# Local attention with softmax reciprocals in PSUM, keys turned between the output halves and copied by VectorE, an earlier second layer, and finer joins

## The chip, the cores and the metric

The kernel runs on one core of one Trainium2 chip. The metric is the device time of one execution in microseconds (us), here the median of three runs. The engines are named as in the profile: PE (TensorE, matrix products), PEld (its weight loads), DVE (VectorE), ACT (ScalarE), POOL (GpSimd) and SP (SyncE, which only issues DMAs here).

## The reference

Eight sequences of 512 tokens by 128 channels pass through two blocks, each followed by a residual sum and a layer norm. All arithmetic is fp32.

```python
x = layernorm(x + global_attention(x))       # 8 heads of 32, 2 key/value heads, gated output
x = layernorm(x + local_ffn(x))

def local_layer(x):                          # twice in local_ffn, with its own weights each time
    h = shift_token(x)
    q, k, v = split(h @ wqkv)                # 8 heads of 64 each
    q, k = l2norm(q) * q_scale, l2norm(k) * k_scale
    q, k = rotary_xpos(q, k)
    o = local_attention(q, k, v)             # windows of 64, each sees itself and the one before
    x = x + o @ wo
    h = layernorm(shift_token(x)) * g + b
    a, g = split(h @ w1 + b1)                # 341 + 341 columns
    return x + (a * gelu(g)) @ w2 + b2
```

## The kernel before, in words

The program has three parts in a row. Each of the five engines has its own program, written by hand in order, and they meet through counting semaphores (`wait_ge`, `then_inc`).

**Global attention** (`global_attention`) goes batch by batch through a software pipeline; about 390 us. Its start loads the constants on SP's queue: the first batch, the identity, the three projection weights, the gate weights, the rotary table, the output weights, and then all of x (2 MB) into `xtok`, which only the residual sum reads. PE waits for all seven constants and for POOL's memsets before its first product; DVE waits for the constants and for `xtok`.

**Join.** `windowed_ffn` is a generator on each engine. While the last batch of global attention drains (`drain` in each engine's part), calls of `advance(following_part)` let the generator run its next stretch. Before, a stretch is one whole tile step.

**Local attention** (in `windowed_ffn`) works on tiles of 128 tokens, 4 to a batch, 32 to a layer. `over_tiles` calls `step` for each tile: 8 tiles written out, a loop on the chip over the 6 middle batches (24 tiles), and 5 steps that drain the pipeline. A step handles several tiles at different stages; a stage with lag k works on the tile k behind. In PE's step the order is: the turn (transposition) of the keys of tile t-2 (`turn_k`, L1231), the projection to q and k of tile t (`project_qk`, L1199), the mask products and the scores of t-2 (`scores`, L1243 and L1253), the turns of the probabilities (L1269), the output projection of t-5 (L1294), the projection to v (L1210), the turn of the queries of t-1 (L1220) and the weighting of the values of t-4 (`weighted`, L1281: four head pairs of four small products each).

DVE's step: the square sums of t-1 (L1539), the reciprocals of the softmax sums of t-3 (L1559), the two divisions (L1565: 128x512 probabilities by the reciprocals, both in SBUF), the maxima of the scores of t-2 (L1544), the first rotary product of t (L1530), the exponentials' bias (L1553), the residual of t-5 (L1572), and the other two rotary products of t (L1534, L1532). The last of them releases POOL and the next projection.

ACT copies turned keys, turned queries and v out of PSUM (L1436, L1430, L1425), squares q and k (L1419), copies outputs and turned probabilities, and computes eight exponentials with their sums (L1443).

POOL adds the rotary halves of the queries (L1121) and of the keys (L1127), clamps the square sums (L1110), copies the next input tile (L1103), raises to the power -1/2 (L1115) and scales the keys (L1134). The scaled keys release PE's `turn_k`.

**FFN** (`ffn`) follows each layer's attention over the 8 batches: up projections (L1347), gelu on ACT (L1485), gating on DVE (L1617), down projections (L1356), and `put_x` (L1626). In the kernel before, the second layer's tile 0 begins after the last down projection.

PSUM has 8 banks; bank 5 holds in turn the turned keys (512 columns) and the output projection (128 columns).

## Time and profile before

| What | Value |
|---|---|
| median of 3 runs | 1142.57 us (1139.0 to 1147.74) |
| profiled execution, its own time | 1142.56 us |
| span of its records | 1140.8 us, so 1.8 us lie around it |
| PE / PEld / DVE busy | 91% / 55% / 79% of the span |
| ACT / POOL busy | 68% / 52% |

The page divides the span into 40 slices of 28.5 us. PE is busy at 80 to 99% throughout. DVE and POOL stand at 99% in the slices of the two local attentions (about 455 to 655 us and 800 to 1025 us), ACT at 90 to 99% where its numbers are highest. A busy share says only that an instruction was in flight: a stalled one counts too.

### The profile page before, as it was taken

What the parts mean: (1) busy time and instruction counts of PE and PEld (TensorE: products, weight loads), DVE (VectorE), ACT (ScalarE), POOL (GpSimd) and SP (SyncE); (2) the same over time, 40 slices, a digit from 0 to 9 for tenths busy, and PEclk for the clock granted to TensorE, in tenths of its full rate; (3) what the DMA queues carried; (4) which work ended last, traced back from release to release, by engine and by line L of the source; (5) the groups of instructions that cost most, each with busy time, mean ns of one, the idle gap of its engine ahead of it and who ended that gap; (6) DMA issues with size and microseconds to landing.
All of it is one profiled execution on the core that took longest, in us unless ns stands there. A gap on an engine that the chain in (4) does not pass through costs nothing.

```text
span 1140.8 us, 28265 instructions
## 1 busy us (share of the span) xinstructions
PE 1037.9 (91%) x8896; PEld 626.0 (55%) x8896; DVE 898.2 (79%) x1416; ACT 781.0 (68%) x2012; POOL 590.4 (52%) x541
## 2 busy tenths in 40 slices
PE   4799999999998887999999979996999999997995
PEld 2445454554553334766666665433666666666442
DVE  1658778787786667999999975656899999995785
ACT  2565666666655547999999983225999999996344
POOL 4001111011011177999999962107999999993222
PEclk8899999999999998999999999998999999999998
DMA  6000000000000010111111111001111111110001
GB/s 178 1 10 2 10 11 0 10 0 10 10 0 1 2 47 14 36 34 32 33 32 33 31 28 41 1 0 47 30 30 37 28 37 28 37 28 20 0 28 47
DMA packets 62067, 28.63 MB, mean 25 GB/s; under 512 B 41099, under 2 KB 52149, under 8 KB 62005
## 3 DMA queue, kind: packets, MB, share of 16 engines
q1 hardware_dynamic: 62004, 27.86, 11.4%
q8 instruction: 33, 0.54, 0.2%
q14 instruction: 30, 0.24, 0.1%
HBM read 8.82 MB, written 2.10 MB: 10 GB/s over the span
## 4 chain that ended last, share of the span: by engine, by line
PE 39%; DVE 29%; issue 18%; ACT 8%; DMA 2%; POOL 2%; DVEq 1%; SPq 1%; ACTq 0%; POOLq 0%
DVE b_probs L1565 10%; PE ps_b L1347 6%; PE ps_a L412 5%; DVE b_ss L1539 5%; PE ps_a L391 5%; PE ps_a L415 4%; ACT b_probs L1443 4%; DVE b_rc L1534 4%; PE ps_a L402 4%; PE ps_b L1356 4%; DVE a_nmax L712 3%; PE ps_a L378 2%; PE ps_b L1199 2%; PE ps_a L369 2%; ACT a_probs L600 2%
## 5 line engine op out<-in xcount | busy, mean ns | idle before, releaser
L1443 ACT ACTIVATE b_probs<-ps_b,b_bias,b_rn 128x128 f32<-128x128 f32 x512 | 226.6, 463 | 22.7 <-DVE b_bias L1553 22.7
L712 DVE TENSOR_REDUCE a_nmax<-ps_a 128x2 fp32r<-128x1024 f32 x128 | 156.1, 1220 | 84.3 <-PE ps_a L391 70.1
L600 ACT ACTIVATE a_probs<-ps_a 128x512 f32<-128x512 f32 x256 | 144.8, 600 | 98.2 <-PE ps_a L402 96.9
L1115 POOL TENSOR_TENSOR b_rn<-b_rn,b_mhalf 128x16 f32<-128x16 f32 x64 | 188.0, 2938 | 0.7 <-POOL b_rn L1110 0.7
L282 POOL TENSOR_TENSOR a_og<-a_outs,a_rden 128x512 f32<-128x512 f32 x16 | 20.5, 1279 | 245.1 <-DVE a_rden L759 245.1
L1565 DVE TENSOR_TENSOR b_probs<-b_probs,b_rden 128x512 f32<-128x512 f32 x128 | 141.4, 1145 | 2.2
L1199 PE MATMUL ps_b<-b_wqkv,b_hT 128*128 128x512 f32 x256 | 125.3, 613 | 4.3 <-DVE b_rs L1532 4.3
L402 PE MATMUL ps_a<-a_qT,a_kT 97*128 97x512 f32 x256 | 108.4, 464 | 4.1 <-ACT a_probs L600 2.8
L1443 ACT ACTIVATION_READ_ACCUMULATOR b_probs<-ps_b,b_bias,b_rn 128x1 f32 x512 | 106.8, 209 | 0.0
L1121 POOL TENSOR_TENSOR b_qk<-b_rc,b_rs 128x512 f32<-128x512 f32 x64 | 81.5, 1273 | 47.7 <-DVE b_rs L1532 46.6
L391 PE MATMUL ps_a<-a_kT,a_qT 96*128 96x512 f32 x256 | 91.8, 440 | 9.8 <-DVE a_nmax L712 8.3
L1127 POOL TENSOR_TENSOR b_qk<-b_rc,b_rs 128x512 f32<-128x512 f32 x64 | 98.7, 1542 | 0.0
L1347 PE MATMUL ps_b<-c_hg,c_w 128*128 128x512 f32 (+1 forms) x192 | 90.4, 595 | 4.1 <-issue 3.1
L1544 DVE TENSOR_REDUCE b_nmax<-ps_b 128x8 f32<-128x1024 f32 x64 | 78.1, 1220 | 17.9 <-PE ps_b L1253 17.9
L1450 ACT COPY b_pT<-ps_b 128x512 f32<-128x512 f32 x128 | 69.4, 590 | 27.5 <-PE ps_b L1269 27.5
L1485 ACT ACTIVATE c_gelu<-ps_b,c_cols 128x512 f32<-128x512 f32 (+1 forms) x48 | 32.9, 686 | 73.7 <-PE ps_b L1347 62.4
L1419 ACT ACTIVATE b_sq<-ps_b 128x1024 f32<-128x1024 f32 x64 | 67.6, 1057 | 21.5 <-PE ps_b L1199 21.5
L1534 DVE TENSOR_TENSOR b_rc<-ps_b,b_tab 128x1024 f32<-128x1024 f32 x64 | 78.3, 1223 | 1.7
L1539 DVE TENSOR_REDUCE b_ss<-b_sq 128x16 f32<-128x1024 f32 x64 | 77.3, 1208 | 0.0
L402 PEld LDWEIGHTS ps_a<-a_qT,a_kT 97*128 97x128 f32 x256 | 47.6, 190 | 53.7 <-ACT a_probs L600 24.8
L1269 PE MATMUL ps_b<-ident_sb,b_probs 128*128 128x128 f32 x512 | 71.4, 282 | 4.6 <-DVE b_probs L1565 4.6
L412 PE MATMUL ps_a<-a_probs,a_v 128*32 128x512 f32 x512 | 69.0, 611 | 5.6 <-ACT a_dens L606 4.7
(122 smaller groups left out, 2250.1 us busy)
## 6 DMA issues: line engine op xcount, KB each, us to landing
b_vmix<-b_v SPq DMA_DIRECT2D x128, 128.0 KB, 2.3
a_qT<-a_nmax SPq DMA_DIRECT2D x256, 0.5 KB, 2.0
a_xstage<-in_x SPq DMA_DIRECT2D x8, 256.0 KB, 2.9
out_x<-xtok SPq DMA_DIRECT2D x8, 256.0 KB, 2.3
b_wqkv<-in_wqkv SPq DMA_DIRECT2D x2, 768.0 KB, 5.5
c_w<-in_w SPq DMA_DIRECT2D x2, 341.0 KB
b_xpos<-in_xpos SPq DMA_DIRECT2D x1, 512.0 KB, 7.3
b_wo<-in_lwo SPq DMA_DIRECT2D x2, 256.0 KB, 5.6
```

Of the source, the lines that this page charges most:

```text
L391: last = pe.matmul(ps[:, S_BANK + t, :], queries, kT[p][0:SPLIT, h // G, :], start=True, stop=True)
L402: pe.matmul(ps[:, ST_BANK + i % NST, :], kT[p][0:SPLIT + 1, h // G, t * P:(t + 1) * P], qT[0:SPLIT + 1, h, :], start=True, stop=True).then ...
L412: pe.matmul(ps[D * j:D * (j + 1), O_BANK, :], v[:, g, t, :], probs[:, g, j, t, :], start=(t == 0), stop=(t == TT - 1))
L600: act.activation(probs[:, h // G, h % G, t, :], ps[:, ST_BANK + i % NST, :], ACT.Exp, scale=SM_SCALE).then_inc(exp_ready.sem, 1)
L712: dve.tensor_reduce(nmax[:, h, 2 * half:2 * half + 2], ps[:, S_BANK:S_BANK + 2, :], AX_X, ALU.max, negate=True).then_inc(max_ready.sem, 1)
L1115: pool.tensor_tensor(rn[:, t, :], rn[:, t, :], mhalf[:], ALU.pow).then_inc(rn_link.sem, 1)
L1199: last = pe.matmul(ps[:, QK_BANK + j, :], hT[:, t, :], wqkv[:, j * INNER:(j + 1) * INNER], start=True, stop=True)
L1347: pe.matmul(ps[0:m, up_bank(n, i, a), :], w1[:, a * HID + i * P:a * HID + i * P + m], hg[:, n % 2], start=True, stop=True).then_inc(up_don ...
L1443: act.activation(probs[:, t % 2, e, :], ps[:, S_BANK + r, a * P:(a + 1) * P], ACT.Exp, scale=rn[:, t, h:h + 1], bias=bias[:, t % 2, e:e + ...
L1534: dve.tensor_tensor(c, x, cos, ALU.mult).then_inc(rot_ready.sem, 1)
L1539: dve.tensor_reduce(ss[:, t, :], sq[:, t % 2, :].rearrange("p (h d) -> p h d", d=LD), AX_X, ALU.add).then_inc(ss_ready.sem, 1)
L1565: dve.tensor_tensor(x, x, rden[:, t % 2, heads, :].to_broadcast([P, PAIRS, P]), ALU.mult).then_inc(p_ready[r].sem, 1)
```

## The change

1. **Reciprocals in PSUM.** `rden` is no longer an SBUF tensor of two buffers but 8 columns of PSUM bank 5, behind the first 128. The division then has one operand in SBUF and one in PSUM. Waits keep the bank's users apart.
2. **Keys.** The turn of the keys moves from the head of PE's step to the middle of the weighting of the step before (two head pairs, the turn, two head pairs). The copy of the turned keys moves from ACT to the head of DVE's step.
3. **Masks apart.** The mask products no longer wait for the turned queries and keys; the scores proper do.
4. **Second layer.** At the last batch of the first layer's FFN, `begin` runs the second layer's step 0: on PE its projections stand ahead of the last up projection, on ACT its squares ahead of the last gelu, on DVE its rotary products behind the last gating and ahead of the last `put_x`.
5. **Finer join.** PE's, POOL's, ACT's and DVE's steps yield twice each, and the drain of global attention hands out these stretches in other numbers.
6. **Start.** The projection weights are issued on ACT's queue. PE waits for the identity alone, then for the weights, then for the rest. DVE no longer waits for `xtok` at its start but at the end of its first head. ACT runs a small tanh first.

```diff
-        sp.dma_start(ident[:], io["ident"]).then_inc(consts_in, 16)
-        sp.dma_start(wqkv[:, 0:H * D], io["wq"][:, 0:H * D]).then_inc(consts_in, 16)
-        sp.dma_start(wqkv[:, H * D:NQK], io["wk"]).then_inc(consts_in, 16)
-        sp.dma_start(wqkv[:, NQK:NQKV], io["wv"]).then_inc(consts_in, 16)
+        sp.dma_start(ident[:], io["ident"]).then_inc(ident_in, 16)
...
     def tensor(pe, following_part):
-        pe.wait_ge(consts_in, CONSTS)
-        pe.wait_ge(consts_set, SETS)
+        pe.wait_ge(ident_in, 16)
...
+            advance(following_part, 2)
+            weighted(n, p, 1, 0, HEAD_BANK)
+            weighted(n, p, 1, 1, HEAD_BANK)
+            pe.wait_ge(xs_ready.sem, xs_ready.at(n - 1, 2))
+            advance(following_part, 2)
+            weighted(n, p, 1, 2, HEAD_BANK)
+            weighted(n, p, 1, 3, HEAD_BANK)
+            pe.wait_ge(outs_ready.sem, outs_ready.at(n, 2 * KV))
+            advance(following_part, 2)
+            out_project(n, HEAD_BANK)
+            advance(following_part, 2)
+            turn_result(n, HEAD_BANK)
             advance(following_part)
...
+        act.dma_start(wqkv[:, 0:H * D], io["wq"][:, 0:H * D]).then_inc(wqkv_in, 16)
...
+        act.activation(tanh[:, 0:D], ones32[:], ACT.Tanh)
...
         dve.wait_ge(consts_in, CONSTS)
-        dve.wait_ge(xtok_in, 16)
-        dve.wait_ge(consts_set, SETS)
...
-    rden = sb("b_rden", [P, 2, LH, 1])
+    rden = ps[:, BANK["k"], P:P + LH].rearrange("p (h o) -> p h o", o=1)
...
+    def begin(l, step):
+        for _ in step(l * B, 0, 0, lambda lag: lag <= 0):
+            pass
...
         def scores(n, t):
-            pe.wait_ge(qT_ready.sem, qT_ready.tile(n, t, 1))
-            pe.wait_ge(kT_ready.sem, kT_ready.tile(n, t, 1))
...
+            pe.wait_ge(qT_ready.sem, qT_ready.tile(n, t, 1))
+            pe.wait_ge(kT_ready.sem, kT_ready.tile(n, t, 1))
+            pe.sem_inc(passed, 1)
...
         def step(n, b, t, there):
-            if there(K_LAG):
-                turn_k(*back(n, t, K_LAG), there)
...
+            yield
             if there(PV_LAG):
-                weighted(*back(n, t, PV_LAG))
+                weighted(*back(n, t, PV_LAG), range(PAIRS // 2))
+            yield
+            if there(K_LAG):
+                turn_k(*back(n, t, K_LAG), there)
+            if there(PV_LAG):
+                weighted(*back(n, t, PV_LAG), range(PAIRS // 2, PAIRS))
...
+            if b == B - 1 and not final:
+                pe.wait_ge(bw_loaded.sem, bw_loaded.at((n + 1) // B, BW))
...
+                begin((n + 1) // B, step)
             up(n, b, 2)
...
+        def keep_kT(n, t):
+            dve.wait_ge(k_turned.sem, k_turned.tile(n, t, 1))
+            dve.wait_ge(s_done.sem, s_done.tile(n, t - 3, 1))
...
+            dve.tensor_copy(out, ps[:, BANK["k"], :].rearrange("p (a e d) -> p a e d", e=2, d=W)).then_inc(kT_ready.sem, 1)
...
-            dve.reciprocal(rden[:, t % 2, :, 0], den[:, t % 2, :]).then_inc(rden_ready.sem, 1)
+            dve.reciprocal(rden[:, :, 0], den[:, t % 2, :]).then_inc(rden_ready.sem, 1)
...
         def step(n, b, t, there):
+            if there(KT_LAG):
+                keep_kT(*back(n, t, KT_LAG))
             if there(SUM_LAG):
                 square_sums(*back(n, t, SUM_LAG))
```

PE's order in the loop over tiles, before: the turned keys (L1231) stand after the whole weighting (L1281).

```order
L1220 MATMUL ps_b<-ident_sb,b_qk 128x128 x4
...
L1281 MATMUL ps_b<-b_pT,b_vmix 64x64 x2
L1281 MATMUL ps_b<-b_pT,b_v 64x64 x2
...
L1231 MATMUL ps_b<-ident_sb,b_qk 128x128 x4
...
L1199 MATMUL ps_b<-b_wqkv,b_hT 128x512 x2
...
L1243 MATMUL ps_b<-b_maskb,b_identb 64x512 x4
L1253 MATMUL ps_b<-b_kT,b_qT 64x128 x16
```

The same engine and place in the changed kernel, where L1301 is the weighting, L1250 the turn of the keys, L1215 the projection, L1260 the masks and L1273 the scores.

```order
L1301 MATMUL ps_b<-b_pT,b_vmix 64x64 x2
L1301 MATMUL ps_b<-b_pT,b_v 64x64 x2
...
L1250 MATMUL ps_b<-ident_sb,b_qk 128x128 x4
L1301 MATMUL ps_b<-b_pT,b_vmix 64x64 x2
L1301 MATMUL ps_b<-b_pT,b_v 64x64 x2
...
L1215 MATMUL ps_b<-b_wqkv,b_hT 128x512 x2
...
L1260 MATMUL ps_b<-b_maskb,b_identb 64x512 x4
L1262 ISA
L1273 MATMUL ps_b<-b_kT,b_qT 64x128 x16
```

Half of the weighting now stands between the turn of the keys and the next projection, and semaphore work (L1262) between masks and scores in the first of the loop's four tiles.

DVE's order at the head of a tile step in the loop, before.

```order
L1539 TENSOR_REDUCE b_ss<-b_sq 128x16
...
L1559 RECIPROCAL b_rden<-b_den 128x8
...
L1565 TENSOR_TENSOR b_probs<-b_probs,b_rden 128x512 x2
...
L1544 TENSOR_REDUCE b_nmax<-ps_b 128x8
```

The same in the changed kernel.

```order
L1590 COPY b_kT<-ps_b 128x4x2x64
...
L1569 TENSOR_REDUCE b_ss<-b_sq 128x16
...
L1598 RECIPROCAL ps_b<-b_den 128x8
...
L1604 TENSOR_TENSOR b_probs<-b_probs,ps_b 128x512 x2
L1574 TENSOR_REDUCE b_nmax<-ps_b 128x8
```

One copy is added ahead of everything else, and the divisions read the reciprocals from PSUM.

PE's order at the end of the first layer's FFN, before.

```order
L1347 MATMUL ps_b<-c_hg,c_w 85x512 x2
L1356 MATMUL ps_b<-c_mid,c_w 128x512 x3
L1199 MATMUL ps_b<-b_wqkv,b_hT 128x512 x2
L1210 MATMUL ps_b<-b_wqkv,b_hT 128x512
L1199 MATMUL ps_b<-b_wqkv,b_hT 128x512 x2
```

The same in the changed kernel, where L1226 is the projection to v, L1375 the up and L1384 the down projection.

```order
L1215 MATMUL ps_b<-b_wqkv,b_hT 128x512 x2
L1226 MATMUL ps_b<-b_wqkv,b_hT 128x512
L1375 MATMUL ps_b<-c_hg,c_w 85x512 x2
L1384 MATMUL ps_b<-c_mid,c_w 128x512 x3
L1215 MATMUL ps_b<-b_wqkv,b_hT 128x512 x2
```

The projections of the second layer's tile 0 have moved ahead of four products of the FFN.

## Rows read from the trace of the kernel before

**Rows 1.** Timeline of PE, one loop tile: start us, duration us, what, idle before.

```profile
585.34 1.88 PE L1199 MATMUL ps_b<-b_wqkv,b_hT 128*128 128x512 f32 x4
...
591.59 0.34 PE L1281 MATMUL ps_b<-b_pT,b_vmix 128*64 128x64 f32 x4
...
592.46 0.29 PE L1281 MATMUL ps_b<-b_pT,b_v 128*64 128x64 f32 x4
593.02 0.66 PE L1231 MATMUL ps_b<-ident_sb,b_qk 128*128 128x128 f32 x4 [0.27 <-POOL b_qk L1134]
593.51 1.88 PE L1199 MATMUL ps_b<-b_wqkv,b_hT 128*128 128x512 f32 x4
```

**Rows 2.** Timeline of DVE, the same tile.

```profile
584.76 1.21 DVE L1539 TENSOR_REDUCE b_ss<-b_sq 128x16 f32<-128x1024 f32 x1
...
586.23 2.37 DVE L1565 TENSOR_TENSOR b_probs<-b_probs,b_rden 128x512 f32<-128x512 f32 x2
588.52 1.22 DVE L1544 TENSOR_REDUCE b_nmax<-ps_b 128x8 f32<-128x1024 f32 x1
...
592.29 0.68 DVE L1532 TENSOR_TENSOR b_rs<-ps_b,b_tab 128x512 f32<-128x512 f32 x1
592.89 1.21 DVE L1539 TENSOR_REDUCE b_ss<-b_sq 128x16 f32<-128x1024 f32 x1
```

**Rows 3.** Timeline of POOL, the same tile.

```profile
585.01 1.27 POOL L1121 TENSOR_TENSOR b_qk<-b_rc,b_rs 128x512 f32<-128x512 f32 x1 [0.21 <-DVE b_rs L1532]
586.23 1.81 POOL L1127 TENSOR_TENSOR b_qk<-b_rc,b_rs 128x512 f32<-128x512 f32 x1
...
588.91 2.93 POOL L1115 TENSOR_TENSOR b_rn<-b_rn,b_mhalf 128x16 f32<-128x16 f32 x1
591.92 1.04 POOL L1134 TENSOR_TENSOR b_qk<-b_qk,b_rn 128x512 f32<-128x512 f32 x1
```

**Rows 4.** Timeline of POOL, start of the second layer, no division running.

```profile
781.82 1.26 POOL L1127 TENSOR_TENSOR b_qk<-b_rc,b_rs 128x512 f32<-128x512 f32 x1
...
783.50 2.93 POOL L1115 TENSOR_TENSOR b_rn<-b_rn,b_mhalf 128x16 f32<-128x16 f32 x1
```

**Rows 5.** All divisions (L1565): durations min/median/max in ns, first and last start.

```profile
L1565 DVE TENSOR_TENSOR b_probs<-b_probs,b_rden x128: 677/693/1771, 423.2 to 1043.3; 128x512 f32<-128x512 f32 x128
```

**Rows 6.** Timeline of PE, weighting followed by the keys' turn without a wait.

```profile
445.82 0.29 PE L1281 MATMUL ps_b<-b_pT,b_v 128*64 128x64 f32 x4
446.04 0.66 PE L1231 MATMUL ps_b<-ident_sb,b_qk 128*128 128x128 f32 x4
```

**Rows 7.** Timeline of all engines at the start.

```profile
2.47 0.49 SPq L224 DMA_DIRECT2D ident_sb<-in_ident  x1
...
7.76 1.11 PE L365 MATMUL ps_a<-ident_sb,a_xstage 128*128 128x128 f32 x4 [7.76 <-DMA a_wo<-in_wo]
8.96 1.28 ACT L578 ACT_TABLE_LOAD   x1 [8.96 <-PE ps_a L365]
...
15.18 0.48 ACT L581 COPY a_qkv<-ps_a 128x384 f32<-128x384 f32 x1 [0.17 <-PE ps_a L369]
...
17.40 0.49 DVE L722 TENSOR_TENSOR a_rot<-a_qkv,a_rope 128x320 f32<-128x320 f32 x1 [17.40 <-DMA xtok<-in_x]
```

**Rows 8.** DMA issues at the start: size and median us from issue to landing.

```profile
ident_sb<-in_ident SPq DMA_DIRECT2D x1, 64.0 KB, 2.6
```

**Rows 9.** Timeline of DVE and PE in the join.

```profile
431.43 3.02 DVE L779 TENSOR_SCALAR a_y<-a_y,a_mv,a_rstd 128x128 f32<-128x128 f32 x4
...
434.50 1.11 PE L430 MATMUL ps_a<-ident_sb,a_y 128*128 128x128 f32 x4 [4.78 <-DVE a_y L779]
```

**Rows 10.** Timeline of PE and DVE, end of the first FFN and start of layer 2.

```profile
763.32 1.92 PE L1347 MATMUL ps_b<-c_hg,c_w 128*85 128x512 f32 x4 [0.99 <-issue]
...
765.35 0.75 DVE L1617 SCALAR_TENSOR_TENSOR c_mid<-ps_b,c_cols,c_gelu 85x512 f32<-85x512 f32 x1
...
772.79 0.68 DVE L1532 TENSOR_TENSOR b_rs<-ps_b,b_tab 128x512 f32<-128x512 f32 x1
```

More of the change, by code:

```diff
@@ L95, with advance @@
 Early = namedtuple("Early", "load prepare")
-def advance(program):
-    next(program, None)
+def advance(program, stretches=1):
+    for _ in range(stretches):
+        next(program, None)
 def global_attention(nc, io, sems, memory, xtok, xs, ident):
@@ L177, in global_attention @@
     mhalf = sb("a_mhalf", [P, TT])
+    ident_in = sems.enter_context(nc.semaphore("ident_in"))
+    wqkv_in = sems.enter_context(nc.semaphore("wqkv_in"))
     consts_in = sems.enter_context(nc.semaphore("consts_in"))
@@ L1223, in turn_k @@
         def turn_k(n, t, there):
-            if there(OUT_LAG + 1):
-                pe.wait_ge(x_added.sem, x_added.tile(n, t + K_LAG - OUT_LAG - 1, 2))
+            if there(OUT_LAG):
+                pe.wait_ge(x_added.sem, x_added.tile(n, t + K_LAG - OUT_LAG, 2))
             else:
                 pe.wait_ge(kT_ready.sem, kT_ready.tile(n, t - 1, 1))
+            if there(DIV_LAG) and not there(OUT_LAG):
+                for r in range(2):
+                    pe.wait_ge(p_ready[r].sem, p_ready[r].tile(n, t + K_LAG - DIV_LAG, 1))
             pe.wait_ge(k_link.sem, k_link.tile(n, t, 2))
@@ L1277, in weighted @@
             pe.wait_ge(oT_ready.sem, oT_ready.tile(n, t - 1, 1))
-            for a in range(PAIRS):
+            for a in pairs:
                 for c, values in ((0, vmix), (1, v)):
@@ L1283, in weighted @@
                                          start=True, stop=True)
-            last.then_inc(pv_done.sem, 1)
+            if PAIRS - 1 in pairs:
+                last.then_inc(pv_done.sem, 1)
         def out_project(n, t, there):
-            if there(K_LAG):
-                pe.wait_ge(kT_ready.sem, kT_ready.tile(n, t + OUT_LAG - K_LAG, 1))
+            if there(KT_LAG):
+                pe.wait_ge(kT_ready.sem, kT_ready.tile(n, t + OUT_LAG - KT_LAG, 1))
             else:
                 pe.wait_ge(x_added.sem, x_added.tile(n, t - 1, 2))
+            if there(DIV_LAG):
+                for r in range(2):
+                    pe.wait_ge(p_ready[r].sem, p_ready[r].tile(n, t + OUT_LAG - DIV_LAG, 1))
             pe.wait_ge(oT_ready.sem, oT_ready.tile(n, t, 1))
@@ L1406, in tensor @@
             pe.sem_inc(passed, 1)
-            yield from over_tiles(pe, l, step, between)
+            yield from over_tiles(pe, l, step, between, True)
             pe.wait_ge(cw_loaded.sem, cw_loaded.at(l, CW))
@@ L1430, in keep_qT @@
             act.copy(qT[:, t % 2].rearrange("p a q -> p (a q)"), ps[:, BANK["q"], :]).then_inc(qT_ready.sem, 1)
-        def keep_kT(n, t):
-            act.wait_ge(k_turned.sem, k_turned.tile(n, t, 1))
-            act.wait_ge(s_done.sem, s_done.tile(n, t - 3, 1))
-            out = kT[:, :, 0:2 * TT * W].rearrange("p a (e t d) -> p a e t d", e=2, t=TT)[:, :, :, t, :]
-            act.copy(out, ps[:, BANK["k"], :].rearrange("p (a e d) -> p a e d", e=2, d=W)).then_inc(kT_ready.sem, 1)
         def exponentials(n, t, r):
@@ L1457, in step @@
         def step(n, b, t, there):
-            if there(K_LAG):
-                keep_kT(*back(n, t, K_LAG))
             if there(Q_LAG + 1):
@@ L1499, in ffn @@
                 scale_h(n + 1)
+            if b == B - 1 and not final:
+                begin((n + 1) // B, step)
             gelus(n, 2)
@@ L1505, in scalar @@
             n0 = l * B
-            yield from over_tiles(act, l, step)
+            yield from over_tiles(act, l, step, begun=True)
             act.wait_ge(cw_loaded.sem, cw_loaded.at(l, CW))
@@ L1574, in step @@
         def step(n, b, t, there):
+            if there(KT_LAG):
+                keep_kT(*back(n, t, KT_LAG))
             if there(SUM_LAG):
@@ L1577, in step @@
             if there(DIV_LAG):
-                reciprocals(*back(n, t, DIV_LAG))
+                reciprocals(*back(n, t, DIV_LAG), there)
                 divide(*back(n, t, DIV_LAG), 1)
                 divide(*back(n, t, DIV_LAG), 0)
+            yield
             if there(MAX_LAG):
@@ L1653, in ffn @@
             gated(n, 2)
+            if b == B - 1 and not final:
+                dve.wait_ge(tab_ready.sem, tab_ready.at((n + 1) // B, 6))
+                dve.sem_inc(passed, 1)
+                begin((n + 1) // B, step)
             if final and b > 0:
@@ L1669, in vector @@
             dve.sem_inc(passed, 1)
-            yield from over_tiles(dve, l, step, between)
+            yield from over_tiles(dve, l, step, between, True)
             for b in range(B):
```

72 lines of the change are left out of this document (40 added, 32 removed).

## The prediction

> **What bounds the kernel now.** I read the page first: in the slices of the two local attentions PE, DVE and POOL are all busy at 99% or close to it, so the busy shares cannot say which of them sets the pace. I then read the timeline of one loop tile, engine by engine, and looked for the loop of dependencies that closes on itself. A tile takes 8.13 us: DVE's square sums start at 584.76 and again at 592.89 [rows 2].
>
> DVE never waits in this tile, but part of its 8.13 us is stalled work. Its two divisions take 2.37 us together, 2.29 from start to start, while the quickest division of the whole run took 677 ns and the median one 693, against 1771 for the longest [rows 5]. The long ones are those that run beside POOL's additions and clamps: POOL's addition of the keys takes 1.81 us next to them [rows 3] and 1.26 where no division runs [rows 4]. From that addition to the power POOL needs 588.91 - 586.23 = 2.68 us beside the divisions [rows 3] and 783.50 - 781.82 = 1.68 us without them [rows 4]. So the two engines hold each other up: 1.00 us a tile on POOL, 2.29 - 1.20 = 1.09 on DVE.
>
> The second thing to see is a loop over two tiles. DVE's last rotary product ends at 592.29 + 0.68 = 592.97 (the one before, 8.13 earlier, at 584.84). POOL's additions start 0.16 after it, at 585.01 [rows 3], and the scaled keys let PE turn them at 593.02 [rows 1], 8.01 later; PE waited 0.27 for them. The turn takes 0.49, then comes the projection at 593.51 [rows 1]. From a projection (585.34) to DVE's maxima of that step (588.52) are 3.18 us, and from the maxima to the end of the last rotary product 592.97 - 588.52 = 4.45 [rows 1, 2]. The sum is 0.16 + 8.01 + 0.49 + 3.18 + 4.45 = 16.29 for two tiles, 8.14 for one, which is the measured pace. The kernel is therefore bound by two things at once, by DVE's stalled row and by this loop. A change has to loosen both.
>
> **The change, part by part: reciprocals and keys.** If the division reads its reciprocals from PSUM, it takes one operand from SBUF. DVE's rotary products already are of that form (one operand in PSUM, one in SBUF): 0.68 us for 512 columns, 0.60 from start to start (592.29 to 592.89 [rows 2]). I take 0.60 for each division, 1.20 for both. The bounds are 0.60 and the present 1.15. The copy of the keys reads 512 columns from PSUM, and the nearest row is the same rotary product: 0.60 more on DVE. DVE's own work is then 8.13 - 1.09 + 0.60 = 7.64 us a tile. ACT loses that copy, and ACT had waits anyway: no gain of its own.
>
> The Trainium skill ("SBUF — State Buffer", section "Who interferes with whom") says that a DVE instruction with two SBUF inputs and a POOL instruction that reads SBUF exclude each other for the whole instruction. By that rule both stalls vanish, 1.00 on POOL and 1.09 on DVE; by the rule's opposite (a stall from something else) none would. The two durations in the rows agree with the rule. The skill's "VectorE: DVE Perf Modes", section on the TRN2 errata, gives a VectorE read of PSUM 62 cycles more than one of SBUF. By it each division would be about 0.06 us dearer; the rows show no such difference (0.68 from PSUM, 0.69 from SBUF).
>
> The two-tile loop loses POOL's 1.00, so keys are ready 7.01 after its start. But the loop gains work: between the turn of the keys and the next projection now stands half of the weighting. The whole weighting runs from 591.59 to 592.46 + 0.12 [rows 1], about 1.0, so half is 0.50. PE's array also changes its tiling twice more a tile. One such change without a wait can be read where the last group of small products starts at 445.82 and the turn at 446.04 [rows 6]: 0.22 where groups follow each other at 0.12, so 0.10 for the change back, and I add 0.05 for the change there. The loop is 0.16 + 7.01 + 0.49 + 0.05 + 0.50 + 0.10 + 3.18 + 4.45 = 15.94, or 7.97 a tile.
>
> PE's own row: from the projection to the end of the weighting 592.58 - 585.34 = 7.24, change back 0.10, turn 0.49, and the two extra changes 0.15: 7.98. The new copy makes DVE wait for the turned keys: 0.16 + 7.01 + 0.66 (the turn to its end) + 0.06 + 0.60 (copy) + 1.23 + 0.24 + 1.20 + 4.45 = 15.61 for two tiles, 7.81 for one. Behind that copy every DVE instruction of the step is queued, and PE's scores wait for it; it is not the longest loop. So what is late next is PE itself. I take 7.97. The 48 tiles of the two loops give 48 x (8.13 - 7.97) = 7.7 us. The ends: with no cost for the changes of tiling 7.85 a tile (13 us), with twice their cost 8.13 (nothing). The tiles outside the loops wait for latencies and I give them nothing.
>
> **Masks apart.** In a steady tile the scores' keys and queries are there before PE comes to the masks, so the part is worth nothing; the semaphore work between masks and scores may cost a few hundredths of a microsecond, which is within the ends above.
>
> **Start.** PE's first product waited until 7.76 for seven constants [rows 7]. The identity's DMA was issued at 2.47 and needed about 2.6 [rows 8], so it is there at 5.1: 2.7 earlier. ACT's table load of 1.28 us [rows 7] stands on the path from PE's turn to the first copy; with the early tanh it is done before: another 1.3. The last projection was copied by 15.18 + 0.48 = 15.66 [rows 7], now about 11.7. DVE began at 17.40 because of `xtok`, now at 11.7: 5.7 us earlier, and the chain into the first scores follows it. The low end is 3 (late weights from ACT's queue, or a PE that runs slower in a shorter run-up), the high end 6.
>
> **Join.** PE stood 4.78 us before the turn of the last result at 434.50, because DVE normalised it only at 431.43 [rows 9], behind a tile's maxima, bias and three rotary products. Now only the first half of a step lies ahead of it. Followed through the new stretches, the normalisation comes near 425 and the fourth tile's projection some 4 us sooner. Against it stands POOL: it now does the first keys' and the second keys' work ahead of the gated product of the second group, which can come some 2.4 us late. I take 4; ends 0 and 6.
>
> **Second layer.** The first rotary products of layer 2 ended at 772.79 + 0.68 = 773.47 [rows 10]. Now the projections of 1.82 and 0.86 us stand ahead of the up projection at 763.32, of which 0.99 was idle [rows 10]. So the FFN's end moves 1.7 later, and the last gating ends near 765.35 + 0.75 + 1.7 = 767.8 instead of 766.1. Behind it three rotary products of 0.60, 1.14 and 0.68 end near 770.2, and the chain of layer 2 starts 3.3 us earlier. `put_x` of the last batch slips behind them, for which nobody waits soon. I take 3.3; ends 1 and 5.
>
> **Sum.** 7.7 + 5.7 + 4.0 + 3.3 = 20.7 us. The profiled execution took 1142.56 us (span 1140.8 plus 1.8 around it), and the median of the runs is 1142.57, so nothing has to be converted: 1142.6 - 20.7 = 1121.9.
>
> **The rivals.**
> *PE takes the loop's gain.* If each change of tiling costs 0.17 (the difference between a small product's 0.29 duration and the 0.12 pitch, [rows 1]) and not 0.10, and the wait between masks and scores adds 0.05 a tile, PE's row is 7.24 + 0.17 + 0.49 + 0.34 + 0.05 = 8.29 at worst; with 0.10 and 0.15 as above and the same 0.05 it is 8.03. In the middle, at 8.15, the loops give nothing: 1142.6 - 13.0 = 1129.6 (at 8.29 they would lose 7.7, 1137). For it speaks that PE idles only 0.27 us in a tile; against it that rows 6 show 0.10. The Trainium skill ("TensorEngine Tiling (Array Packing)", section Key Properties) says that a change of tiling mode drains TensorE; by that rule this is the rival that happens, and rows 6 bear out a part of it only.
>
> *The stalls have another cause.* If the division does not get shorter in PSUM, DVE's row is 8.13 + 0.60 = 8.73, POOL keeps its 8.01, and the loops lose 48 x 0.60 = 29 us: 1142.6 - 13.0 + 28.8 = 1158. The place is the divisions, and it decides for slower once DVE's row is over 8.13 + 13.0/48 = 8.40, that is, when the divisions lose less than 0.33 of the 1.09. Against it speak rows 3 to 5.
>
> *The joins give little.* The loops go as forecast, but the chain in the join goes over POOL, and the start is held by the weights: 7.7 + 3 + 0 + 2 = 12.7, so 1130.
>
> *Loosened more.* Changes of tiling cost nothing and the tiles at the layers' edges gain as well: 13 + 5.7 + 5 + 4 = 28, so 1115.
>
> **How the numbers follow.** Forecast 0.50, PE takes the gain 0.20, joins give little 0.10, loosened more 0.16, other cause of the stalls 0.04. A measurement of this kernel can tell about 1% (11.4 us) from no change, so the border to "no change" is at 1131.1. The forecast and the last rival lie below it but for a small tail; of the two rivals near 1130 about a half. That makes 0.84 faster, 0.12 the same, 0.04 slower. The range leaves out the stall rival and the tails: 1111 to 1131.
>
> **What would show it.** In the changed profile: divisions of 0.68 us each and none near 1.7; POOL's addition of the keys at 1.26 everywhere; tiles of 7.97 us; a wait of DVE in front of the copy of the keys; DVE's first instruction near 11.7; layer 2's first rotary products about 3 us earlier against the last up projection before them. The forecast is wrong if the tiles still take 8.1 us (the loop is then PE's or goes through a wait that I did not see), or if divisions over 1 us remain.

## The result, and the profile after

The changed kernel took 1127.98 us (median of 6 runs, 1126.56 to 1129.15) against 1141.87 of the kernel before (6 runs beside it): a ratio of 0.9874, 95% interval 0.985 to 0.9898, so 13.9 us less. The prediction was 1121.9, within 1111 to 1131. The profiled execution took 1127.86 us, its span 1126.0.

The page of the changed kernel, busy time by engine, and the shares of the chain that ended last:

```profile
PE 1048.3 (93%) x8896; PEld 628.6 (56%) x8896; DVE 880.9 (78%) x1480; ACT 753.6 (67%) x1949; POOL 536.8 (48%) x541
...
PE 74%; DVE 9%; issue 7%; POOL 4%; ACT 3%; DMA 1%; SPq 0%; DVEq 0%; ACTq 0%; POOLq 0%
```

The chain that ended last now lies on PE for 74% of the span (39% before, with 29% on DVE), which points to PE as the engine that sets the pace of the loops. PE's timeline of one loop tile, which answers to [rows 1] (start, duration, then line, operation and tile):

```profile
576.47 1.98 PE L1215 MATMUL ps_b<-b_wqkv,b_hT 128*128 128x512 f32 x4
...
582.81 0.34 PE L1301 MATMUL ps_b<-b_pT,b_vmix 128*64 128x64 f32 x4
582.98 0.29 PE L1301 MATMUL ps_b<-b_pT,b_v 128*64 128x64 f32 x4
583.10 0.29 PE L1301 MATMUL ps_b<-b_pT,b_vmix 128*64 128x64 f32 x4
583.21 0.29 PE L1301 MATMUL ps_b<-b_pT,b_v 128*64 128x64 f32 x4
583.43 0.66 PE L1250 MATMUL ps_b<-ident_sb,b_qk 128*128 128x128 f32 x4
584.02 0.34 PE L1301 MATMUL ps_b<-b_pT,b_vmix 128*64 128x64 f32 x4
...
584.42 0.29 PE L1301 MATMUL ps_b<-b_pT,b_v 128*64 128x64 f32 x4
584.63 1.98 PE L1215 MATMUL ps_b<-b_wqkv,b_hT 128*128 128x512 f32 x4
```

The tile takes 584.63 - 576.47 = 8.16 us, and no row carries a wait. Before, tiles took 8.15 in the mean of the loop (471.11 to 658.66, 23 tiles); the prediction's 8.13 is one tile of it. DVE and POOL in the same tile, answering to [rows 2, 3]:

```profile
578.02 1.29 DVE L1604 TENSOR_TENSOR b_probs<-b_probs,ps_b 128x512 f32<-128x512 f32 x2
579.75 1.22 DVE L1574 TENSOR_REDUCE b_nmax<-ps_b 128x8 f32<-128x1024 f32 x1 [0.44 <-PE ps_b L1273]
```
```profile
576.20 1.28 POOL L1135 TENSOR_TENSOR b_qk<-b_rc,b_rs 128x512 f32<-128x512 f32 x1 [1.17 <-DVE b_rs L1562]
```

The two divisions take 1.29 us (2.37 before), and DVE waits 0.44 for the scores where it never waited. POOL is idle 1.17 before its first addition. So the stalls went as forecast, and the loops gained nothing from it. The time came from elsewhere. Here are the moments of the two profiled executions at which the same work starts on PE:

| start on PE, us | before | after | shift | gained since the last line |
|---|---|---|---|---|
| first projection of layer 1 | 396.85 | 391.25 | -5.6 | 5.6: the start |
| projection of tile 4 | 437.80 | 428.49 | -9.3 | 3.7: the join |
| last projection of layer 1's loop | 658.66 | 649.91 | -8.75 | -0.55: the loop |
| first up product of its FFN | 694.11 | 682.56 | -11.55 | 2.8: the last tiles of the layer |
| layer 2, projection of tile 4 | 798.19 | 784.16 | -14.0 | 2.5: FFN and early step |
| last projection of layer 2's loop | 1018.40 | 1005.02 | -13.4 | -0.65: the loop |
| first up product of the last FFN | 1052.51 | 1037.65 | -14.9 | 1.5: the last tiles |

The two stretches with the loops (27 tiles each, from tile 4 on) lost 1.2 us; the start, the joins and the ends of the layers gave 16.1. A good part of what the ends gave is the granted clock of TensorE and not the change: see the paragraph on the clock behind the experiments.

### The profile page after: what moved, and what is told of

Its sections match the earlier page's. It is cut to its first block, busy times and chain, and to the rows that moved or that the text cites. A ratio compares the mean times of both kernels' runs of the same rounds, so it can differ in the third digit from the quotient of the medians.

```text
span 1126.0 us, 28473 instructions
## 1 busy us (share of the span) xinstructions
PE 1048.3 (93%) x8896; PEld 628.6 (56%) x8896; DVE 880.9 (78%) x1480; ACT 753.6 (67%) x1949; POOL 536.8 (48%) x541
## 4 chain that ended last, share of the span: by engine, by line
PE 74%; DVE 9%; issue 7%; POOL 4%; ACT 3%; DMA 1%; SPq 0%; DVEq 0%; ACTq 0%; POOLq 0%
PE ps_b L1215 10%; PE ps_b L1301 6%; PE ps_b L1375 6%; PE ps_a L410 5%; PE ps_b L1289 5%; PE ps_a L389 5%; PE ps_b L1273 4%; PE ps_b L1318 4%; PE ps_a L413 4%; PE ps_a L400 4%; PE ps_b L1226 4%; PE ps_b L1384 3%; PE ps_b L1250 3%; DVE a_nmax L717 3%; PE ps_a L376 2%
## 5 line engine op out<-in xcount | busy, mean ns | idle before, releaser
L1215 PE MATMUL ps_b<-b_wqkv,b_hT 128*128 128x512 f32 x256 | 130.2, 632 | 4.7 <-DVE b_rs L1562 2.6
L1135 POOL TENSOR_TENSOR b_qk<-b_rc,b_rs 128x512 f32<-128x512 f32 x64 | 81.3, 1271 | 95.6 <-DVE b_rs L1562 91.6
L1375 PE MATMUL ps_b<-c_hg,c_w 128*128 128x512 f32 (+1 forms) x192 | 90.4, 595 | 3.1 <-issue 2.1
L1604 DVE TENSOR_TENSOR b_probs<-b_probs,ps_b 128x512 f32<-128x512 f32 x128 | 82.2, 684 | 2.2
L1141 POOL TENSOR_TENSOR b_qk<-b_rc,b_rs 128x512 f32<-128x512 f32 x64 | 81.4, 1272 | 0.0
```

What stands on the lines that cost most here:

```text
L1141: pool.tensor_tensor(qk[:, p, 1, :], rc[:, p, 1, :], rs[:, p, 1, :], ALU.add).then_inc(k_link.sem, 1)
L1215: last = pe.matmul(ps[:, QK_BANK + j, :], hT[:, t, :], wqkv[:, j * INNER:(j + 1) * INNER], start=True, stop=True)
L1375: pe.matmul(ps[0:m, up_bank(n, i, a), :], w1[:, a * HID + i * P:a * HID + i * P + m], hg[:, n % 2], start=True, stop=True).then_inc(up_don ...
L1604: dve.tensor_tensor(x, x, rden[:, heads, :].to_broadcast([P, PAIRS, P]), ALU.mult).then_inc(p_ready[r].sem, 1)
```

## Experiments on the loops

**The keys turned behind the weighting.** PE's weighting is one stretch again:

```diff
                 weighted(*back(n, t, PV_LAG), range(PAIRS // 2))
             yield
-            if there(K_LAG):
-                turn_k(*back(n, t, K_LAG), there)
             if there(PV_LAG):
                 weighted(*back(n, t, PV_LAG), range(PAIRS // 2, PAIRS))
+            if there(K_LAG):
+                turn_k(*back(n, t, K_LAG), there)
```

> The changed kernel, only PE's turn of the keys moved from between the two halves of the weighting to behind the second half, so that the weighting is one stretch of 64-wide tiles again. Theory (PE's row sets the pace of the changed loop, and each change back from the weighting's tiling costs about 0.20 us, 0.10 as a gap and 0.10 in a longer first instruction): a tile takes 8.16 - 0.20 = 7.96 us, the 48 loop tiles give 9.6 us, so about 1118 us. The two-tile loop over the keys would be 7.13 + 0.59 + 3.28 + 4.44 = 15.4, or 7.7 a tile, and must not bind. Rival (the keys are the limit: the changed loop stays near 8.16 whatever the tiling does, since they are now turned about 0.6 us later on PE): 1128 us or a few more. Second rival (DVE, which now waits for the turned keys before their copy): over 8.16 a tile, slower than 1128.

Measured: 1112.5 us, ratio 0.9753 (0.9734 to 0.9772), 15.5 less than the changed kernel by the medians. PE's timeline and the copy of the keys on DVE in this run:

```profile
576.62 0.34 PE L1301 MATMUL ps_b<-b_pT,b_vmix 128*64 128x64 f32 x4
...
577.48 0.29 PE L1301 MATMUL ps_b<-b_pT,b_v 128*64 128x64 f32 x4
577.70 0.66 PE L1250 MATMUL ps_b<-ident_sb,b_qk 128*128 128x128 f32 x4
578.19 1.95 PE L1215 MATMUL ps_b<-b_wqkv,b_hT 128*128 128x512 f32 x4
580.07 0.41 PE L1260 MATMUL ps_b<-b_maskb,b_identb 64*64 64x512 bf16 x4
```
```profile
578.48 0.69 DVE L1590 COPY b_kT<-ps_b 128x512 f32<-128x512 f32 x1 [0.38 <-PE ps_b L1250]
```

Ten tiles take 641.00 - 562.49 = 78.51 us: 7.85 each. The rows say where one break cost 0.3. The weighting takes 577.70 - 576.62 = 1.08 against 0.62 + 0.61 in two pieces (0.15); the turn 0.49 against 0.59, because the change into the small tiles lay behind it (0.10); the projection 1.88 to the masks against 1.92 (0.04). DVE waits for the turned keys, as forecast, and nobody waits for DVE. Theory holds, and both rivals (keys, DVE) fall; only the size (0.20) was low.

**One more break.** To check the price in the other direction:

```diff
             if there(K_LAG):
-                turn_k(*back(n, t, K_LAG), there)
+                turn_k(*back(n, t, K_LAG), there, range(PAIRS // 2))
             if there(PV_LAG):
-                weighted(*back(n, t, PV_LAG), range(PAIRS // 2, PAIRS))
+                weighted(*back(n, t, PV_LAG), range(PAIRS // 2, PAIRS - 1))
+            if there(K_LAG):
+                turn_k(*back(n, t, K_LAG), there, range(PAIRS // 2, PAIRS))
+            if there(PV_LAG):
+                weighted(*back(n, t, PV_LAG), range(PAIRS - 1, PAIRS))
```

> The changed kernel with one more break in the weighting: two transposes of the keys after pairs 0 and 1, two more after pair 2, then pair 3. The work is the same. Theory (a change of tiling there and back costs about 0.20 us and PE never waits): tiles of 8.16 + 0.20 = 8.36 us, 48 x 0.20 = 9.6 us slower than the changed kernel, about 1138. Rival (what PE lost in the changed loop is not in the changes of tiling but in the waits for semaphores around them): 8.16 to 8.2, about 1128 to 1130.

Measured: 1144.73 us, ratio 1.0035 (1.0019 to 1.0051), 16.7 more than the changed kernel by the medians. The tile takes 8.46 (573.16 to 581.62). Around one half of the keys' turn in this run:

```profile
580.12 0.44 PE L1250 MATMUL ps_b<-ident_sb,b_qk 128*128 128x128 f32 x2
580.48 0.34 PE L1302 MATMUL ps_b<-b_pT,b_vmix 128*64 128x64 f32 x4
```

No break 7.85, one 8.16, two 8.46: about 0.30 us each, and the work is the same in all three. The rival (waits around the breaks) falls: no row of PE in this tile carries a wait, and the gaps stand where the tiling changes. The theory's direction holds, its price of 0.20 is too low. The rule that the prediction weighed (the Trainium skill, "TensorEngine Tiling (Array Packing)", Key Properties: a change of tiling mode drains TensorE) agrees with these runs, and the price is theirs.

**Reciprocals back in SBUF.**

```diff
-    rden = ps[:, BANK["k"], P:P + LH].rearrange("p (h o) -> p h o", o=1)
+    rden = sb("b_rden", [P, 2, LH, 1])
```

> The changed kernel with the reciprocals back in SBUF, all else as it is. Theory (two operands in SBUF make the division and POOL's additions hold each other up): divisions of about 1.2 us in the mean, DVE's row 8.16 - 0.44 + 1.09 = 8.81 us a tile, POOL's keys 1.0 later; with 48 tiles 0.65 x 48 = 31 us slower than the changed kernel, about 1159. Rival (the stalls had another cause that the change removed as well, such as the order of the keys): divisions stay near 0.68 and the time near 1128.

Measured: 1150.65 us, ratio 1.007 (1.0051 to 1.0089), 22.7 more than the changed kernel by the medians (the theory said 31); tiles alternate between about 8.3 and 8.65, 8.48 in the mean. Groups of instructions of this run (after the bar: busy us and mean ns of one; then idle time before them), then PE's turn of the keys:

```profile
L1604 DVE TENSOR_TENSOR b_probs<-b_probs,b_rden 128x512 f32<-128x512 f32 x128 | 96.9, 796 | 2.2
```
```profile
L1124 POOL TENSOR_SCALAR b_rn<-b_ss 128x16 f32<-128x16 f32 x64 | 41.5, 649 | 4.6 <-DVE b_ss L1569 3.9
L1117 POOL COPY b_hT<-xs 128x128 f32 (+1 forms) x64 | 40.6, 635 | 2.4 <-issue 2.4
```
```profile
575.76 0.65 PE L1250 MATMUL ps_b<-ident_sb,b_qk 128*128 128x128 f32 x4 [0.44 <-POOL b_qk L1148]
```

The same two groups of the changed kernel, and its divisions:

```profile
L1604 DVE TENSOR_TENSOR b_probs<-b_probs,ps_b 128x512 f32<-128x512 f32 x128 | 82.2, 684 | 2.2
```
```profile
L1117 POOL COPY b_hT<-xs 128x128 f32 (+1 forms) x64 | 18.7, 293 | 2.4 <-issue 2.4
L1124 POOL TENSOR_SCALAR b_rn<-b_ss 128x16 f32<-128x16 f32 x64 | 16.2, 253 | 3.4 <-DVE b_ss L1569 3.2
```

The theory has the cause right and who pays wrong. In the new order the divisions lie beside POOL's short clamp and copy. Now these wait (649 and 635 ns against 253 and 293), 0.74 us a tile on POOL, and the divisions lose only 0.11 each. The keys come late, and PE waits for them. In these rows the delay falls on whoever comes second. Where a pair of divisions starts at 569.80, inside a key addition (569.12 to 570.39), the addition keeps its 1.27 us and the pair takes 1.74; the clamp behind it takes 0.69. The mean duration of one engine's instructions doesn't measure the whole.

**Reciprocals in PSUM alone, in the kernel before.** The waits on `p_ready`, also added to `out_project`, and the one on `kT_ready` keep the bank in order.

```diff
-    rden = sb("b_rden", [P, 2, LH, 1])
+    rden = ps[:, BANK["k"], P:P + LH].rearrange("p (h o) -> p h o", o=1)
...
+            if there(DIV_LAG + 1):
+                for r in range(2):
+                    pe.wait_ge(p_ready[r].sem, p_ready[r].tile(n, t + K_LAG - DIV_LAG - 1, 1))
             pe.wait_ge(k_link.sem, k_link.tile(n, t, 2))
...
+            if there(K_LAG):
+                dve.wait_ge(kT_ready.sem, kT_ready.tile(n, t + DIV_LAG - K_LAG, 1))
```

> The kernel before with one part of the change alone: reciprocals in PSUM (in the bank of the keys and outputs, with the waits that keep that bank in order). Theory (stalls gone, DVE's row 8.13 - 1.09 = 7.04, the two-tile loop 15.3 or 7.6 a tile, PE's own row 7.24 + 0.20 + 0.49 = 7.93 with one unbroken weighting): PE sets the pace at 7.93, 48 x 0.20 = 9.6 us less than before, about 1133. Rival (the added waits of that bank, PE's projection of the output and the turn of the keys behind the divisions, or ACT's copy of the keys, bind in place of the stalls): 8.0 to 8.2 a tile, 1136 to 1145.

Measured: 1143.52 us, ratio 1.0019 (1.0005 to 1.0033). The divisions take 683 ns each, yet the tile takes 8.11 (560.33 to 657.59, twelve tiles). This refutes the theory; what came is its rival, in which ACT's copies bind in place of the stalls, and the rows show how. PE and ACT of this run:

```profile
578.64 0.41 PE L1246 MATMUL ps_b<-b_maskb,b_identb 64*64 64x512 bf16 x4 [0.22 <-ACT b_qT L1436]
```
```profile
577.30 0.61 ACT L1442 COPY b_kT<-ps_b 128x512 f32<-128x512 f32 x1
577.77 0.64 ACT L1436 COPY b_qT<-ps_b 128x512 f32<-128x512 f32 x1
```

PE waits for ACT's copy of the queries, and the masks start 0.23 after its end (577.77 + 0.64 = 578.41). ACT in turn was in its exponentials, which wait for the bias, which waits for these scores: a ring over a single tile. From the masks (578.64) it is 1.35 to the maxima (579.99), 1.74 to the bias (581.73) and 0.19 to the exponentials (581.92); these take 3.48 (573.82 to 577.30 in the tile before), and from their end over both copies to the next masks it is 578.64 - 577.30 = 1.34. The sum is 8.10. Was it there before the change? ACT and PE of the kernel before, for the tile of [rows 1]:

```profile
586.29 0.63 ACT L1430 COPY b_qT<-ps_b 128x512 f32<-128x512 f32 x1
```
```profile
587.16 0.41 PE L1243 MATMUL ps_b<-b_maskb,b_identb 64*64 64x512 bf16 x4
```

The copy ends at 586.92, the masks start 0.24 later: nearly the same distance as where PE waits. The kernel before had a third limit with next to no slack (8.11 in a tile of 8.15), which no wait in the rows of this tile shows. That the waits added for the bank hold the tile is ruled out by the next run, which has them too.

**That, and the masks apart.** The kernel before with both:

```diff
-            pe.wait_ge(qT_ready.sem, qT_ready.tile(n, t, 1))
-            pe.wait_ge(kT_ready.sem, kT_ready.tile(n, t, 1))
             for r in range(2):
                 pe.wait_ge(exp_ready[r].sem, exp_ready[r].tile(n, t - 1, PAIRS))
             pe.sem_inc(passed, 1)
...
+            pe.wait_ge(qT_ready.sem, qT_ready.tile(n, t, 1))
+            pe.wait_ge(kT_ready.sem, kT_ready.tile(n, t, 1))
+            pe.sem_inc(passed, 1)
             even, odd = t * W, TT * W + t * W
```

> The kernel before with the reciprocals in PSUM (as in the run of that part alone) and the masks apart, so that PE's masks don't wait for ACT's copies of the queries. Theory (with the reciprocals alone the pace is a ring of 8.11 us over one tile: masks and scores, maxima, rotary product and bias, eight exponentials, ACT's copies of keys and queries, masks again; the masks are 0.24 us of it): 8.11 - 0.24 = 7.87 us a tile, as good as PE's own row of 7.85 with an unbroken weighting; 48 x 0.24 = 11.5 us less than that run, about 1132. Rival (the ring goes through something else, such as the reciprocals behind ACT's copy of the keys): 8.1 a tile, 1143.

Measured: 1126.39 us, ratio 0.9871 (0.9849 to 0.9892), with tiles of 7.86 (565.66 to 652.09, eleven tiles). PE in this run:

```profile
580.84 0.66 PE L1234 MATMUL ps_b<-ident_sb,b_qk 128*128 128x128 f32 x4
581.33 1.88 PE L1199 MATMUL ps_b<-b_wqkv,b_hT 128*128 128x512 f32 x4
583.14 0.41 PE L1244 MATMUL ps_b<-b_maskb,b_identb 64*64 64x512 bf16 x4
```
```profile
582.55 0.63 ACT L1437 COPY b_qT<-ps_b 128x512 f32<-128x512 f32 x1
```

The masks start at 583.14 while the copy of the queries still runs (to 583.18). Two parts of the change, without a new start or join, give as much as the whole change did: 17.1 us less than the reciprocals alone by the medians, 0.25 x 48 = 12 of it in the loops. The theory of the ring holds (7.86 against 7.87), and the rival with 8.1 falls, but the time is 5.6 below the 1132 expected. Some of that lies in the tiles at the layers' ends (from the last projection to the first up product 33.9 us here, 35.7 with the reciprocals alone), where the granted clock differed too: 0.95 here, 0.90 there.

**The masks alone.** The same diff without the reciprocals:

> The kernel before with the masks apart and nothing else; the reciprocals stay in SBUF. Theory (before, VectorE's row with its stalled divisions is 8.13 us and the loop over the keys 8.14, and the masks are in neither): nothing is gained in the loops, 1142 within 3 us. Rival (the ring through ACT's copies is the true limit before, too, and the stalled divisions only fill VectorE's waits): 7.9 a tile, 1130.

Measured: 1139.83 us, ratio 0.9988 (0.9977 to 0.9999), tiles of 8.09 in the first loop and 8.14 in the second, divisions still 1123 ns. The theory holds, and the rival (7.9 a tile) falls. Each part alone gives next to nothing, both together 15.8 us by the medians: that is what limits of nearly one length look like.

**Two ways out of the ring.** On the version with the keys turned last, first the masks back behind their waits, with VectorE copying the keys; then the masks apart, with `keep_kT` back on ACT:

```diff
             for r in range(2):
                 pe.wait_ge(exp_ready[r].sem, exp_ready[r].tile(n, t - 1, PAIRS))
+            pe.wait_ge(qT_ready.sem, qT_ready.tile(n, t, 1))
+            pe.wait_ge(kT_ready.sem, kT_ready.tile(n, t, 1))
```
```diff
         def step(n, b, t, there):
+            if there(KT_LAG):
+                keep_kT(*back(n, t, KT_LAG))
             if there(Q_LAG + 1):
                 keep_qT(*back(n, t, Q_LAG + 1))
```

> The version with the keys turned behind the whole weighting (1112.5 us), with the masks behind the waits for queries and keys again, while VectorE still copies the keys. Theory (the ring over one tile is 8.11 us with ACT's copy of the keys and the masks behind it; without that copy it is 0.47 shorter, 7.64, so the masks need not be apart): PE's row of 7.85 stays the pace, within 2 us of 1112.5. Rival (the masks apart are what loosens the tile, whoever copies the keys): 8.0 to 8.1 a tile, 1120 to 1125.

> The version with the keys turned behind the whole weighting (1112.5 us), with the copy of the keys given back to ACT, the masks apart. Theory (with the masks apart the ring is 8.11 - 0.24 = 7.87 us, just PE's row of 7.85, as in the kernel before with reciprocals in PSUM and masks apart): within 2 us of 1112.5. Rival (ACT, which has all its copies again, holds up the joins or the layers' ends, where VectorE would be free): 1116 to 1120. If DVE's free time counts instead: 1109.

Measured: 1114.73 us (0.9765, 0.9753 to 0.9778) with tiles of 7.85, and 1111.07 us (0.9725, 0.9708 to 0.9743) with tiles of 7.83. Either edit opens the ring alone, and in the middle of either loop (500 to 620 and 850 to 980 us) PE waits for nothing: it sets the pace in both. The first is 2.2 above 1112.5, just outside its theory's 2 us, and far from its rival's 1120; the second agrees with its theory. The second is the fastest version found, 30.7 us below the kernel before by the medians: the change without its copy on VectorE and without the keys in the midst of the weighting. Its lead on the version with the keys last (1112.5) is within the intervals, so the copy on VectorE is not shown to bring anything on top of the masks apart, nor to cost anything.

## Experiments on the start and the joins

Each takes one part out of the changed kernel: the early step of layer 2 (all three `begin` blocks), the new start (ACT's queue, split waits, early tanh), the finer join (one yield a step, old counts). One place of each:

```diff
-            if b == B - 1 and not final:
-                begin((n + 1) // B, step)
```
```diff
-        act.dma_start(wqkv[:, 0:H * D], io["wq"][:, 0:H * D]).then_inc(wqkv_in, 16)
...
-        pe.wait_ge(ident_in, 16)
+        pe.wait_ge(consts_in, CONSTS)
+        pe.wait_ge(consts_set, SETS)
```
```diff
                 turn_q(*back(n, t, Q_LAG), there)
-            yield
...
-            advance(following_part, 4)
+            advance(following_part, 2)
             gated(n, 1)
```

> The changed kernel without the early first step of layer 2: it starts behind the FFN of layer 1, as before. Theory (the term of the prediction, 3.3 us, and the trace of the changed kernel, where layer 2's first rotary products come 3.7 us earlier against the FFN): 3.3 to 3.7 us more than the changed kernel, about 1131.5, with the first rotary products of layer 2 some 3.5 us later against the first up product of the FFN. Rival (the early step only displaces the last part of the FFN, and the second tile of layer 2 waits elsewhere): within 1 us of 1128. The shift at the second tile of layer 2 read in the traces is only 3.1 us, so 3 is as good a number.

> The changed kernel with the old start: all weights from SP's queue, PE, DVE and ACT waiting for all constants, no early tanh. Theory (the term of 5.7 us, and 5.6 read at the first projection of layer 1): about 5.6 us more than the changed kernel, 1133.6, with DVE's first instruction near 17.4. Rival (part of what the start wins is lost again in the global attention, so less comes back): 2 to 4 us more, 1130 to 1132.

> The changed kernel with the coarse join of before: one stretch a step, the old counts of stretches. Theory (the term of 4.0 us; 3.6 read at tile 4's projection): 3.6 to 4 us more than the changed kernel, about 1132, with the normalisation of the last result behind the maxima, bias and rotary products again. Rival (the chain in the join goes over POOL, whose keys now come ahead of the gated product, so that the finer join gives little): within 1 us of 1128.

| taken out | time, us | ratio to before | interval | more than the change |
|---|---|---|---|---|
| early step | 1129.59 | 0.9892 | 0.9873 to 0.991 | 2.1 |
| start | 1131.31 | 0.9908 | 0.9892 to 0.9923 | 3.9 |
| join | 1131.66 | 0.9906 | 0.9888 to 0.9924 | 3.7 |

(The last column is the difference of the ratios to 0.9874, times 1142; with intervals of 0.2% each these are known to some 3 us.) The time of the old start lies in its rival's range, not its theory's (its profiled execution took 1133.43, as the theory says); that of the early step between its theory's and its rival's. The traces are sharper. First the normalisation of the last result on DVE and its turn on PE, with the old join and then in the changed kernel:

```profile
427.76 1.12 PE L428 MATMUL ps_a<-ident_sb,a_y 128*128 128x128 f32 x4 [5.67 <-DVE a_y L782]
```
```profile
422.96 1.11 DVE L784 TENSOR_SCALAR a_y<-a_y,a_mv,a_rstd 128x128 f32<-128x128 f32 x4
```
```profile
424.38 0.60 PE L428 MATMUL ps_a<-ident_sb,a_y 128*128 128x128 f32 x4
...
427.61 1.09 PE L1250 MATMUL ps_b<-ident_sb,b_qk 128*128 128x128 f32 x4 [2.62 <-POOL b_qk L1148]
```

The wait of [rows 9] is back with the old join and gone with the new one, where PE waits 2.62 for POOL's keys instead. From the first projection of layer 1 to that of tile 4 it is 431.06 - 390.14 = 40.92 us with the old join and 428.49 - 391.25 = 37.24 in the changed kernel, so 3.7 is the join's worth. Then DVE's first instruction, with the old start and in the changed kernel:

```profile
17.24 0.49 DVE L724 TENSOR_TENSOR a_rot<-a_qkv,a_rope 128x320 f32<-128x320 f32 x1 [17.24 <-ACT a_qkv L585]
```
```profile
12.40 0.49 DVE L727 TENSOR_TENSOR a_rot<-a_qkv,a_rope 128x320 f32<-128x320 f32 x1 [12.40 <-ACT a_qkv L586]
```

4.8 earlier here, and the first projection of layer 1 comes at 391.25 instead of 396.58: 5.3. The moment varies by itself: in the eight profiled kernels with the new start it comes at 390.1 to 392.4, in the five with the old one at 395.2 to 396.9. Without the early step, the first rotary products of layer 2 end at 761.72 + 0.68 = 762.40, in the changed kernel at 758.24, 3.7 apart once the 0.5 is taken off by which that FFN started later:

```profile
761.72 0.68 DVE L1554 TENSOR_TENSOR b_rs<-ps_b,b_tab 128x512 f32<-128x512 f32 x1
```
```profile
757.56 0.68 DVE L1562 TENSOR_TENSOR b_rs<-ps_b,b_tab 128x512 f32<-128x512 f32 x1
```

By tile 4 (787.30 against 784.16) 2.6 of it is left. So in the traces the join gives what its theory says and the start nearly so, and the early step somewhat less than its theory's 3.3 to 3.7 by tile 4; the rival under which the join gives nothing falls. By the times alone, the start and the early step remain open between theory and rival.

**The granted clock in the joins and ends.** In the loops of all these profiles the granted clock is 1.00 (2.4 GHz). In the joins and ends, behind waits of PE, it falls in some executions to 0.50 (1.2 GHz) for a few microseconds, and in others, behind the same wait in the same code, it doesn't. This is the end of layer 1 in the changed kernel and then with the old join:

```profile
673.90 0.63 PE L1289 MATMUL ps_b<-ident_sb,b_probs 128*128 128x128 f32 x4 [2.34 <-DVE b_probs L1604]
```
```profile
676.28 1.09 PE L1286 MATMUL ps_b<-ident_sb,b_probs 128*128 128x128 f32 x4 [2.35 <-DVE b_probs L1599]
```

And this the start of layer 2, in the same order, now with the slow clock in the changed kernel:

```profile
765.80 1.09 PE L1250 MATMUL ps_b<-ident_sb,b_qk 128*128 128x128 f32 x4 [2.79 <-POOL b_qk L1148]
```
```profile
769.29 0.63 PE L1247 MATMUL ps_b<-ident_sb,b_qk 128*128 128x128 f32 x4 [2.79 <-POOL b_qk L1146]
```

What it costs, by the mean granted clock of whole stretches:

| stretch | kernel | us | granted clock |
|---|---|---|---|
| last projection of the loop to first up product, layer 1 | before | 35.45 | 0.90 |
| | changed | 32.65 | 1.00 |
| | changed, with the old join | 33.77 | 0.95 |
| the same, layer 2 | before | 34.11 | 0.95 |
| | changed | 32.63 | 1.00 |
| layer 2, projection of its first tile to that of tile 4 | changed | 33.55 | 0.90 |
| | changed, with the old join | 30.36 | 1.00 |

At a clock of 0.95 in both, an end takes 34.11 us before and 33.77 with the change's code, 0.3 apart. So of the 2.8 and 1.5 us that the ends gave, some 0.3 each is left when the clock is equal (an estimate from these rows); the rest came with the clock. Whether the change makes the falls rarer is open: before, PE waits at the masks of the ends for ACT's copy, and in the changed kernel only 0.75 us at that place, for the exponentials.

```profile
677.47 0.41 PE L1243 MATMUL ps_b<-b_maskb,b_identb 64*64 64x512 bf16 x4 [2.06 <-ACT b_qT L1430]
```

At the start of layer 2 the changed kernel's profile loses 3.2 us against the one with the old join. That is why the profiled execution with the old join took 1127.91 us, as much as the changed kernel's, although its join cost 3.7. How often the clock falls in a kernel's other executions, no run here shows.

## Why the prediction was right, and where not

The time lies in the range and the direction was right, but 6 us above the forecast. The prediction's own sign of being wrong, tiles that still take 8.1 us, came, and the case that happened in the loops is the rival "PE takes the loop's gain": it gave 1129.6 with 8.15 us a tile; measured were 1128.0 and 8.16. The rival's 0.05 between masks and scores did not come (0.24 from start to start, 0.23 before); the changes of tiling made up all of it.

- **Stalls of the divisions:** right (684 ns each, 0.60 from start to start; POOL's key addition 1272 ns in the mean).
- **Loops, 7.7 us:** the step that failed. The sum for PE's row used 0.15 for the two extra changes of tiling: 0.10 read off rows 6, which is only the gap ahead of a turn, and 0.05 that no row gave. The gap behind the turn and the longer products beside it were missed. Without a break the row is 7.85, near the 7.83 that the same working gives; with one it is 8.16. A break costs 0.30, just what the freed engines had won, so the term became -1.2 us.
- **"Masks apart: worth nothing":** wrong as a reading. PE did not wait at the masks, but they started as soon after ACT's copy as if it had. With the divisions shortened, this ring holds the tile at 8.11; that PE was "late next" is true only because the masks apart or the copy on VectorE, either of which is enough, opened it. "ACT loses that copy: no gain of its own" has the same fault.
- **A wait of DVE in front of the copy of the keys:** not there in the loops of the changed kernel, where the copy at 576.05 follows the work before it without a wait. It shows only with the keys turned last (0.38), and nobody waits for it. That it isn't on the longest loop was right.
- **Start, 5.7 us:** 5.6 between the two traces, with a spread of some 2 us in that moment. DVE began at 12.40, 5.0 earlier and not the 5.7 of the working. **Join, 4.0 us:** 3.7. **Second layer, 3.3 us:** 2.5 at its tile 4 (3.7 at its first rotary products), in an execution that had lost 3.2 us to the clock just there.
- **Tiles at the layers' ends, nothing:** 4.3 us between the two profiles. By the granted clock, some 0.7 of it is the change's and 3.6 the clock's, which the sum has no term for. That the masks apart shorten the ends is not shown: the version with masks apart and the copy on ACT has ends of 35.46 and 35.47 us (clock 0.90), as long as before.

In sum 20.7 - 8.9 (loops) - 0.1 - 0.3 - 0.8 + 4.3 = 14.9, the 14.8 by which the span fell. Two errors, on the loops and on the ends, cancelled in part. That the time fell into the range is luck to this extent: with the loops' term as measured and nothing at the ends, the sum gives 1130.8, at the range's edge.

## What to carry to other kernels

Before you predict what is late next, close every ring of the tile, also those in which no engine is seen waiting: a start that follows its producer by the same gap as in a true wait has no slack. Count the changes of TensorE's tiling per tile, and keep the small products in one stretch: here a break cost 0.30 us, all that the freed engines had won. Test the parts of a bundle alone and in pairs: here reciprocals in PSUM and masks apart are enough for tiles of 7.86 us, the copy on VectorE is not shown to bring anything on top, and the keys in the midst of the weighting took the gain away. And before you put a few microseconds between two profiles down to a change, compare the granted clock of that stretch.
